# Layer 1 of a two-layer network: batch 0's feed-forward steps right behind its first projection, its split on GpSimd, row maxima from the end of batch 1 on

**Profiler page.** One profiled execution on the slowest core, in us unless ns is written; L12 is line 12 of the kernel. 1 busy time (PEld: TensorE's weight loads), 2 busy tenths in 40 slices (PEclk: granted clock), 3 DMA queues, 4 the chain that ended last, 5 costly groups with the idle time before them and its releaser, 6 DMA issues. The chain is left out here.

```text
span 621.3 us, 8011 instructions
## 1 busy us (share of the span) xinstructions
PE 535.3 (86%) x2728; PEld 236.5 (38%) x2728; DVE 477.5 (77%) x747; ACT 326.7 (53%) x485; POOL 283.4 (46%) x246
## 2 busy tenths in 40 slices
PE   2998248999999999999999978379998999989985
PEld 1532013323333333332333323235565555555543
DVE  6485728899899989999899957725667887878831
ACT  2446648666566646565766112121127666667673
POOL 2000007889798979899798970006650000000000
PEclk9899558999999999999999999679999999999999
DMA  8222582252444444244423109882222443434200
GB/s 256 101 71 68 195 302 102 94 177 90 144 140 136 151 154 152 96 160 135 147 73 101 52 0 215 208 113 103 103 104 42 79 80 60 80 64 75 43 21 18
DMA packets 49515, 69.93 MB, mean 113 GB/s; under 512 B 5195, under 2 KB 26723, under 8 KB 49091
## 3 DMA queue, kind: packets, MB, share of 16 engines
q1 hardware_dynamic: 49315, 69.33, 39.9%
q0 software_dynamic: 160, 0.10, 0.1%
HBM read 57.09 MB, written 11.93 MB: 111 GB/s over the span
## 5 line engine op out<-in xcount | busy, mean ns | idle before, releaser
L770 POOL TENSOR_TENSOR hC<-h,c_rep 128x1024 f32<-128x1024 f32 x64 | 150.9, 2359 | 99.5 <-DVE h L753 98.1
L753 DVE TENSOR_TENSOR_SCAN h<-dA,bank 128x1024 f32<-128x1024 f32 x64 | 146.3, 2285 | 2.1
L1435 DVE TENSOR_REDUCE rowmax<-bank 128x1 f32<-128x384 f32 (+3 forms) x176 | 105.4, 636 | 20.4 <-PE bank L1083 19.6
L671 ACT ACTIVATE dA<-delta_rep,A 128x512 f32<-128x512 f32 (+1 forms) x128 | 81.6, 710 | 27.5 <-DVE h L753 27.3
L776 POOL TENSOR_TENSOR weighted<-hidden,w_rep 128x512 f32<-128x512 f32 x64 | 81.3, 1270 | 18.9 <-PE bank L610 18.0
L1294 ACT ACTIVATE probs<-bank 128x896 f32<-128x896 f32 x64 | 58.9, 921 | 45.2 <-PE bank L1127 45.2
L681 ACT ACTIVATE silu_g<-bank 128x512 f32<-128x512 f32 x68 | 39.9, 597 | 77.0 <-PE bank L588 76.5
L745 DVE TENSOR_TENSOR bank<-du_rep,bank 128x1024 f32<-128x1024 f32 x64 | 78.1, 1221 | 2.0 <-issue 2.0
L597 PE MATMUL bank<-xnP,gate_v 128*128 128x512 f32 x128 | 69.5, 625 | 6.3 <-DVE hidden L733 5.8
L972 POOL COPY v_aug<-v_all 128x32 f32<-128x32 f32 x64 | 10.5, 209 | 131.6 <-PE bank L1144 131.6
L610 PE MATMUL bank<-weighted,down 128*128 128x512 f32 x128 | 68.5, 618 | 0.0
(11 more groups left out here) (177 smaller groups left out, 730.3 us busy)
## 6 DMA issues: line engine op xcount, KB each, us to landing
w_rep<-comb_dram SPq DMA_DIRECT2D x64, 256.0 KB, 3.2
delta_rep<-delta_dram SPq DMA_DIRECT2D x32, 256.0 KB, 3.9
du_rep<-du_dram SPq DMA_DIRECT2D x32, 256.0 KB, 3.4
c_rep<-c_dram SPq DMA_DIRECT2D x16, 256.0 KB, 3.4
q_rows<-q_stack SPq DMA_DIRECT2D x16, 192.0 KB, 3.5
k_rows<-k_stack SPq DMA_DIRECT2D x16, 192.0 KB, 4.4
q_free<-q_stack SPq DMA_DIRECT2D x16, 192.0 KB, 5.0
delta_dram<-delta SPq DMA_DIRECT2D x3, 512.0 KB, 6.6
```

Source lines behind the costliest of these rows:

```text
L671: ins = nc.scalar.activation(dA[:, n % A_SLOTS, g, g:], delta_rep[:, r % REP_SLOTS, g, g:], ACT.Exp, scale=scale)
L753: nc.vector.tensor_tensor_scan(row(h[:, n % 2]), row(dA[:, n % A_SLOTS]), row(bank[:, DBU:DBU + 2, :]), 0.0, ALU.mult, ALU.add).then_inc(s ...
L770: nc.gpsimd.tensor_tensor(hC[:, n % C_SLOTS], h[:, n % 2], c_rep[:, q, :].unsqueeze(1).to_broadcast([P, 2, SEQ]), ALU.mult).then_inc(hC_do ...
L1435: nc.vector.reduce_max(rowmax[:, i, heads[0]:heads[-1] + 1], src, AX_X).then_inc(max_done, 1)
```

**Old kernel.**

| | before |
|---|---|
| median of 3 runs | 622.23 us (621.96 to 624.54) |
| the profiled execution's own time | 623.21 us |
| its span in the profile | 621.3 us |
| TensorE matmuls busy | 535.3 us (86%) |
| VectorE busy | 477.5 us (77%) |
| ScalarE busy | 326.7 us (53%) |
| GpSimd busy | 283.4 us (46%) |

**Reference program.**

```python
xn = layernorm(x)                       # x: layer 0's output with its residual
q = xn @ wq + xn @ Aq @ Bq * 4;  k = xn @ wk;  v = xn @ wv + xn @ Av @ Bv * 4
q, k = rope(q), rope(k)                 # 16 heads of 8
scores = causal(q k^T / sqrt(8));  att = softmax(scores) @ v @ wo
ffn = (silu(xn @ w_gate.T / 127) * (xn @ w_up.T / 127)) @ w_down.T / 127
out = x + att + ffn
```

**Patch.** The order of the calls is changed on TensorE, ScalarE and VectorE. Batch 0's gate, up, value and down steps come right behind `rotated(0, 0)`, and the transposes, statistics and norms of batches 1 to 3 stand between them. Batch 0's split moves from VectorE (`first_split`, now gone) to GpSimd, with the other batches'. The 22 early chunks of row maxima start at step 4 of batch 1: 4 of them in batch 1, 9 in batch 2, 9 in batch 3. In the loop, `rotated(b, 0)` and `rotated(b, 1)` now belong to their own batch, with matmuls between the two. Semaphores `first_parts` and `later_parts` become one pair, `parts_ready`.

```diff
...
@@ -877,9 +875,13 @@
                 return k
         return None
 
-    def early_chunk(b, k):
-        n = (b - 1) * SLOTS + k
-        return n if 0 <= n < EARLY else None
+    def early_chunks(b, k):
+        if b == 1:
+            return [k - 4] if k >= 4 else []
+        if b == 0:
+            return []
+        n = 4 + 9 * (b - 2) + k
+        return [n] if k < 7 else [n, n + 1]
 
     def batch_of(t):
         return t // G if 0 <= t < NT and t % G == G - 1 else None
@@ -948,7 +949,7 @@
         def split(b, k):
             x, rest = rot_c[:, k, :], rot_s[:, k, :]
             hi, mid, low = (qk_parts[:, b % 2, k, m, :] for m in range(PARTS))
-            step = 4 * (2 * (b - 1) + k)
+            step = 4 * (2 * b + k)
             pool.wait_ge(rope_done, 2 * (2 * b + k) + 2)
             nc.gpsimd.tensor_tensor(x, x, rest, ALU.add).then_inc(turn_step, 1)
             pool.wait_ge(turn_step, step + 1)
@@ -972,7 +973,7 @@
                 ins = nc.gpsimd.tensor_copy(v_aug[:, t % 2, :, hl, 0:DH], v_all[:, b * TPB:(b + 1) * TPB, c:c + DH])
             ins.then_inc(v_set, 1)
 
-        for b in range(1, BATCH):
+        for b in range(BATCH):
             split(b, 0)
             split(b, 1)
         for t in range(NT):
@@ -1086,8 +1087,7 @@
             mm.then_inc(s1_ready, 1)
 
         def early(b, k):
-            n = early_chunk(b, k)
-            if n is not None:
+            for n in early_chunks(b, k):
                 max_chunk(n // NCH, n % NCH)
 
         def turn_max(t):
@@ -1188,34 +1188,56 @@
         turn_mixed(1)
         turn_xn(0)
         rotated(0, 0)
+        gate(0)
+        up(0)
+        turn_xn(1)
+        turn_mixed(2)
+        gate(1)
+        up(1)
         rotated(0, 1)
-        turn_mixed(2)
-        turn_xn(1)
-        gate(0)
+        value(0)
+        gate(2)
+        up(2)
+        turn_xn(2)
         turn_mixed(3)
-        turn_xn(2)
+        down(0)
+        gate(3)
+        up(3)
+        rotated(1, 0)
+        value(1)
+        gate(4)
         turn_xn(3)
-        for b in range(BATCH):
-            gate(C * b + 1)
+        up(4)
+        early(1, 4)
+        rotated(1, 1)
+        early(1, 5)
+        gate(5)
+        early(1, 6)
+        up(5)
+        early(1, 7)
+        down(1)
+        gate(6)
+        for b in range(2, BATCH):
+            rotated(b, 0)
             up(C * b)
             early(b, 0)
-            value(b)
+            gate(C * b + 1)
             early(b, 1)
             if b == BATCH - 1:
                 turn_max(0)
+            value(b)
+            early(b, 2)
+            rotated(b, 1)
+            up(C * b + 1)
+            early(b, 3)
             gate(C * b + 2)
-            up(C * b + 1)
-            early(b, 2)
-            gate(C * b + 3)
-            early(b, 3)
+            early(b, 4)
             up(C * b + 2)
-            early(b, 4)
-            rotated(b + 1, 0)
             early(b, 5)
-            rotated(b + 1, 1)
             early(b, 6)
             down(b)
             early(b, 7)
+            gate(C * b + 3)
         pe.wait_ge(wo_in, 16)
         for s in range(NT + 2):
             done = batch_of(s - 2)
@@ -1312,17 +1334,25 @@
         ins.then_inc(w_cast, 1)
         keep_xnT(0)
         std_of(1)
+        silu(0)
         keep_xnT(1)
+        silu(1)
         std_of(2)
+        keep_v(0)
+        silu(2)
+        keep_xnT(2)
         std_of(3)
-        keep_xnT(2)
+        silu(3)
+        keep_v(1)
+        silu(4)
         keep_xnT(3)
-        silu(0)
-        for b in range(BATCH):
+        silu(5)
+        silu(6)
+        for b in range(2, BATCH):
             silu(C * b + 1)
-            keep_v(b)
             if b == BATCH - 1:
                 keep_max(0)
+            keep_v(b)
             silu(C * b + 2)
             silu(C * b + 3)
         for s in range(NT + 2):
@@ -1389,26 +1419,10 @@
             dve.wait_ge(rot_ready, x + 1)
             if x == 0:
                 dve.wait_ge(table_in, 32)
-            if b == 1:
-                dve.wait_ge(first_parts[k], 1)
-            if b > 1:
-                dve.wait_ge(later_parts[k], b - 1)
+            if b > 0:
+                dve.wait_ge(parts_ready[k], b)
             nc.vector.tensor_tensor(rot_c[:, k, :], bank[:, ROT_BANK, :], cos[:], ALU.mult).then_inc(rope_done, 1)
             nc.vector.tensor_tensor(rot_s[:, k, :], bank[:, ROT_BANK + 1, :], sin[:], ALU.mult).then_inc(rope_done, 1)
-
-        def first_split(k):
-            x, rest = rot_c[:, k, :], rot_s[:, k, :]
-            hi, mid, low = (qk_parts[:, 0, k, m, :] for m in range(PARTS))
-            dve.wait_ge(rope_done, 2 * k + 2)
-            nc.vector.tensor_tensor(x, x, rest, ALU.add).then_inc(split_step, 1)
-            dve.wait_ge(split_step, 4 * k + 1)
-            nc.vector.tensor_copy(hi, x).then_inc(split_step, 1)
-            dve.wait_ge(split_step, 4 * k + 2)
-            nc.vector.tensor_tensor(rest, x, hi, ALU.subtract).then_inc(split_step, 1)
-            dve.wait_ge(split_step, 4 * k + 3)
-            nc.vector.tensor_copy(mid, rest).then_inc(split_step, 1)
-            dve.wait_ge(split_step, 4 * k + 4)
-            nc.vector.tensor_tensor(low, rest, mid, ALU.subtract).then_inc(first_parts[k], 1)
 
         def hidden(x):
             b, m = x // C, x % C
@@ -1488,27 +1501,39 @@
         normalise_input(0)
         statistics(1)
         mix_outputs(3)
+        normalise_input(1)
         rope(0, 0)
-        first_split(0)
+        hidden(0)
+        statistics(2)
+        hidden(1)
+        normalise_input(2)
         rope(0, 1)
-        first_split(1)
-        normalise_input(1)
-        statistics(2)
+        hidden(2)
         statistics(3)
-        normalise_input(2)
+        add_ffn(0)
         normalise_input(3)
-        for b in range(BATCH):
+        hidden(3)
+        rope(1, 0)
+        hidden(4)
+        early(1, 4)
+        rope(1, 1)
+        early(1, 5)
+        early(1, 6)
+        hidden(5)
+        early(1, 7)
+        add_ffn(1)
+        for b in range(2, BATCH):
+            rope(b, 0)
             hidden(C * b)
             early(b, 0)
             early(b, 1)
+            early(b, 2)
+            rope(b, 1)
             hidden(C * b + 1)
-            early(b, 2)
             early(b, 3)
+            early(b, 4)
             hidden(C * b + 2)
-            early(b, 4)
-            rope(b + 1, 0)
             early(b, 5)
-            rope(b + 1, 1)
             early(b, 6)
             add_ffn(b)
             early(b, 7)
```

More of the change, by code:

```diff
@@ L849, in layer1 @@
         "hg_ready", "hv_ready", "silu1_ready", "hid_done", "down_ready", "x2_done"))
[L850 to L853, removed]
+    rot_ready, rope_done, v_ready, v_kept, turn_step = (sem(n) for n in (
+        "rot_ready", "rope_done", "v1_ready", "v_kept", "turn_step"))
+    parts_ready = [sem(f"parts_ready{k}") for k in range(2)]
     parts_out = [sem(f"parts_out{b}") for b in range(BATCH)]
@@ L866, in layer1 @@
     EARLY = 2 * NCH
-    SLOTS = 8
     out_dram = out.rearrange("b (n p) c -> b p n c", p=P)
@@ L894, in store_parts @@
         def store_parts(b):
-            ready, count = (first_parts, 1) if b == 0 else (later_parts, b)
-            sp.wait_ge(ready[0], count)
+            sp.wait_ge(parts_ready[0], b + 1)
             for c, n in ((0, 3), (3, 2), (5, 1)):
@@ L899, in store_parts @@
                 sp.dma_start(dst, qk_parts[:, b % 2, 0, 0:n, :]).then_inc(parts_out[b], 16)
-            sp.wait_ge(ready[1], count)
+            sp.wait_ge(parts_ready[1], b + 1)
             for c, part, n in ((0, 0, 3), (3, 1, 2), (5, 2, 1)):
@@ L962, in split @@
             pool.wait_ge(turn_step, step + 4)
-            nc.gpsimd.tensor_tensor(low, rest, mid, ALU.subtract).then_inc(later_parts[k], 1)
+            nc.gpsimd.tensor_tensor(low, rest, mid, ALU.subtract).then_inc(parts_ready[k], 1)
         def gather(t):
```

**Outcome.** The edit saved 2.4% of the run time.

The changed kernel takes 608.45 us (median of 4 runs, 606.81 to 610.68), beside 622.79 us for the kernel before (median of 4, 621.96 to 624.54). The ratio is 0.9761, 95% interval 0.9732 to 0.9791: faster by 14.3 us. The profiled execution took 606.81 us, with a span of 604.9 us.

The account below looks back on a forecast made before the run. The prediction took layer 1's stage to fill TensorE except at its start, where it mostly waits. Gains of 20 + 3 us less 6 + 3 + 2 given back make 12 us net: 610 us, range 603 to 617.

Parts of the forecast that it names:

- idle time of TensorE, filled: Start of layer 1, 384 to 405 us: TensorE is busy only 8.2 of 21 us, and batch 0's steps fill that hole.
- The attention loop kept its length: Behind layer 1's first stage: the attention loop keeps its order and its length.
- The way to a loss: Batch 3's stores end near the attention loop, maxima transfers queue behind; with longer stacks wait and low clock, 627 us.
- The head start of about 20 us: At the first row maxima, at about 404: TensorE arrives about 20 us ahead of the old order.
- batch 0's feed-forward and value matmuls: Start of layer 1: batch 0's gate, up, value and down steps are about 12 us of TensorE work at full clock.
- The wait for the stacks: At the first row maxima: loads go out near 405, land near 411, and TensorE stands 6 us.
- its clock cost: After TensorE's stand at the first row maxima: a lower clock costs perhaps 2 to 3 us more.
- The second gain: Later batches: a projection no longer waits for the two multiplications before it, about 1.3 us each, 3 in the sum.
- The 2 us set aside for table loads: ScalarE, square-root and SiLU steps alternating: four more table loads at 1.28 us, half hidden behind matmuls, 2 us given back.
- the split on GpSimd as a help: Batch 0's split on GpSimd: batch 1's normalisation no longer stands behind two splits; GpSimd's steps take 4.8 us.

**Why the prediction came out near, and which of its steps were wrong.**

**The main cause was foreseen: idle time of TensorE, filled.** The prediction said that TensorE idled at the start of layer 1 while VectorE worked, and that batch 0's feed-forward matmuls would fill that time. This is the main cause of the gain. With those matmuls behind the norms again, in the old order, and all else of the change kept, the first stage of layer 1 (from its first weight load to the first exponential of the attention loop) took 91.5 us, where the changed kernel takes 78.8 and the kernel before 93.8. So 12.7 of the 15.0 us gained hang on that order. The attention loop kept its length as forecast, 155.6 us before and 155.5 after. Forecast were 610 us and a net gain of 12; measured were 608.45 and 14.3. The way to a loss that the prediction named, the transfers of the maxima queued behind batch 3's stores, did not come: in the kernel after, TensorE waited 0.7 us for the first of them.

**The head start of about 20 us came true, but not from its one term.** TensorE reaches the first row maxima 31.7 us after the stage's start. In the kernel with the old order restored it does so after 51.2 us, 19.5 us later. Of these, 13.0 us are idle time of TensorE that is gone (14.4 us in that kernel, 1.5 in the changed one). The other 6.5 us are the clock: the same steps kept TensorE busy 36.7 us at a mean granted clock of 0.83, and 30.2 us at 1.00. The prediction saw the low clock but gave it no price, and it sized batch 0's feed-forward and value matmuls at 12 us at full clock, where the trace has six gate and up steps of 0.86 us, a value step of 0.95 and a down step of 2.94, 9.1 us in all. That its 20 was so near is in part luck.

**The wait for the stacks was oversized, its clock cost was right.** The prediction gave back 6 us for the wait and 2 to 3 us for the low clock behind it. TensorE came to the first row maxima, and GpSimd to the end of the k split, when they were expected (31.7 and 26.1 us from the stage's start), but the wait was 4.2 us: from the k store to the first load of the stacks it took 3.7 us, and not the 6.8 us of before that the prediction carried over. (By its own figures, 404 and 411, the wait would have been 7 us and not 6.) The time of the store seems to decide this. In the kernel before it went out 20.8 us after the stage's start, when the DMA engines were full (share 1.03 to 1.13 from 392 to 395), and in the same kernel with four unneeded adds on GpSimd it went out at 20.8 us again and took 6.7 us. In the other six kernels it went out at 23.6 us or later and took 3.7 to 4.3 us; in the changed kernel the share had come down to 0.00 by then. No run moved the store alone, so the full engines as the cause are argued. The granted clock was 0.79 in the wait and 0.55 in the 5.6 us behind it, that is, mostly at the lower level of 1.2 GHz after TensorE had stood idle. Four useless matmuls put into the wait kept it at 1.00, and from the first row maxima to the loop it then took 40.6 us and not 43.0: 2.4 us for the clock. (The stage got 2.3 us shorter; the medians, 606.4 and 608.45 us, do not separate the two kernels.) The Trainium skill, TensorE: Matmul & The Clock Gate, section "HAM oscillation — how this bites in real kernels", tells of a kernel whose waits for transfers throttle the clock so that the next work starts cold; the traces here agree, at 0.55 behind the wait and 1.00 where it was filled. The sum closes: 19.5 - 4.2 - 2.4 = 12.9 us, beside 12.7 measured.

**The second gain was oversized.** The 1.3 us for each later batch, 3 us in the sum, came from the waits of a projection for the two multiplications ahead of it. Those waits did go, from 4.0 us to 0.0. But all that separates the kernel before from the changed one without batch 0's new place was 2.2 us, of which the split on GpSimd makes 1.0 in the old order. That leaves about 1.2 us for the new loop, the moved maxima included, if the two simply add. The 2 us set aside for table loads are not seen as a term of their own: there are four more, of 1.28 us each, but they are already inside the 19.5 us of head start. One of them, at 386.67, stands in the chain of waits that ends with the stacks' landing.

**The step that failed outright: the split on GpSimd as a help.** The prediction counted on the norm of batch 1 no longer standing behind the two splits, and priced GpSimd only by its own 4.8 us. It did not see two things. First, in the new order VectorE had the time. With batch 0's splits put back on VectorE and the rest of the change kept, the kernel took 605.97 us, ratio 0.9718 where the change has 0.9761, and the stage was 2.9 us shorter, 75.9 us. (The 95% intervals of the two ratios, 0.9669 to 0.9767 and 0.9732 to 0.9791, overlap, so this rests on the stage's length.) The new order with the splits left on VectorE is thus worth 17.9 us of stage, and the move to GpSimd takes 2.9 of them back. The stacks land about as early either way (35.3 and 35.8 us from the stage's start), so a TensorE that is faster up to there only waits longer, and its clock falls; 2.4 of the 2.9 us are that clock. Second, VectorE's normalising steps are held up by GpSimd's operations. In the old order, moving the splits alone brought the norm 4.0 us forward and then stretched its four steps from 1.12 to 3.65 us, so that the stage gained 1.0 us and the time did not clearly move (ratio 0.9982, 0.9952 to 1.0012). With the old kernel untouched but for four useless adds on GpSimd at that moment, the same steps took 5.39 us, beside 5.28 us of adds. The Trainium skill, SBUF — State Buffer, section "SBUF: two separate sides", says that VectorE and GpSimd share one pair of ports as an exclusive lock, held for a whole instruction by whoever starts first, where VectorE runs in a 2-port mode. By that, each step should wait for one add, and the trace agrees: the longest of the steps took 1.42 us beside adds of 1.3 us, where one alone takes 0.34 us. No trace shows that these steps run in such a mode; the traces show only their times.

So the forecast sum was 20 + 3 - 6 - 3 - 2 = 12 us for the stage, and the terms measured are 19.5 + 2.2 - 4.2 - 2.4 = 15.1, beside 15.0. The wait (1.8 us) and the table loads (2 us) were priced too high, and these two make up most of the difference. The new loop was priced too high as a gain (3 us for about 1.2), and the 1.0 us that the split brought in the old order covered part of that. So the sum came out near partly because errors cancelled.

What is left in this change: without row maxima in batch 1 nothing waited for the stacks, and the stage was 5.0 us shorter still (605.04 us, ratio 0.9696), although batch 2, with 11 chunks of maxima in place of 9, then took 16.2 and not 15.0 us. Whether this adds to the splits on VectorE was not tried.

**What to carry to other kernels.**

When an engine idles at the start of a stage, look for matmuls of the first batch that need only what is ready, and put the other batches' preparation between them; that was worth 12.7 us here, in idle time and in clock together. Then look for the next fixed arrival, here a transfer's landing: work taken off the chain ahead of it only lengthens the wait, and a long wait of TensorE costs its clock too. Price a move to GpSimd by what VectorE does at the same moment, not by GpSimd's idle time alone.

**What the runs showed of the hardware that was not expected.**

- Four normalising steps of 128x128 float32 on VectorE took 1.12 us alone, 1.70 us in the kernel after (batch 1's norm), 3.65 us beside the split on GpSimd, and 5.39 us beside four adds of 128x512. VectorE's multiplications with one operand in PSUM kept their 0.69 and 0.68 us beside the split on GpSimd, and four statistics of 128x128 their 0.87 us.
- Useless matmuls made the stage shorter: 3.4 us of them in a wait of TensorE took 2.3 us off the stage.
- The attention loop, the same in all these kernels, took 155.4 to 155.6 us in four profiled executions and 157.7 to 158.0 in the other four. Up to 130.5 us after its start all eight agree within about 0.1 us. What follows, the same 175 matmuls, took 25.05 us at a granted clock of 0.95 in the kernel after, and 27.40 us at 0.84 in the one with the filled wait. The last 20 us of these two:

```profile
585.46:604.90 19.44, 11.59 (x116) 6.14 (x115) 2.33 (x7) 7.83 (x13) 0.00 (x0) 0.94 0.05 16
```

```profile
584.26:604.00 19.74, 13.36 (x112) 6.95 (x110) 1.79 (x5) 6.86 (x11) 0.00 (x0) 0.77 0.04 13
```

That is 2.3 us of spread in a part that no edit here touches, as large as several of the effects; what sets the clock there stays open. The kernel before alone, in 19 runs on one chip, spread from 619.98 to 626.66 us. This is why the kernels are compared above by the length of the stage.
